# A recommendation tower on one core: layers 1 and 2 of the last unit, tile by tile in 128-column matmuls

## The chip, the core and the metric
One core of a Trainium2 chip. The metric is the device time of one launch in microseconds (us), the median of several runs. A profile of one further execution is read for the reasons; in it, times are us from the span's start unless marked ns.

## What is computed
The reference gathers 26 embedding vectors of 128 numbers for each of 2048 samples, puts them beside a dense vector, takes the dot products of all 351 pairs of the 27 vectors, and sends the dense vector, the pairs, and the dense vector again through three layers:

```python
combined = jnp.concatenate([dense_output[:, None, :], embeddings], axis=1)   # 2048 x 27 x 128
interactions = jnp.einsum('bfd,bgd->bfg', combined, combined)
interactions_flat = interactions[:, iu, ju]                                   # 351 pairs
z = jnp.concatenate([dense_output, interactions_flat], axis=1)
h = jnp.concatenate([z, r_dense_output], axis=1)                              # 607
h = jnp.maximum(h @ W_top1 + b_top1, 0.0)                                     # 512
h = jnp.maximum(h @ W_top2 + b_top2, 0.0)                                     # 256
y = h @ W_top3                                                                # 1
```

## The kernel before
The samples are worked through in U = 8 units of N = 256, each of two tiles of 128 samples. Ten small tables are looked up on TensorE with one-hot matmuls (`look_up`), sixteen are gathered by GpSimd's indirect DMAs into `emb` and turned on TensorE (`turn`); all vectors lie turned in `embT`. `grams` takes the dot products of each sample's vectors with each other into `gp`, and ScalarE copies them to `gram` (`gram_out`). To bring the pairs onto the partitions, SP writes `gram` to a scratch tensor in DRAM (`write_gram`) and reads it back in 15 DMAs into `pairs` (`read_pairs`; `READS` holds them in order, five for each of ZC = 3 chunks of 117 rows; the last chunk has one more row of ones for the bias).

The matmuls of layers 1 and 2 are in fp32r, and for exactness each operand is cut into a high and a low part. The high part is a conversion, the low part is the source minus the high part. `three` then issues three matmuls for one product: high x high, high x low, low x high. Every matmul has its own weights of 128 columns, the moving operand is the samples.

Each engine's program is written out by hand in its own order, and engines are tied by semaphores only. In the last unit there is no next unit's work to fill waits with, and it has an order of its own. SP writes and reads scratch by tile: `write_last(0)`, 15 reads of tile 0 (`read_last`, L182), `write_last(1)` (L264, L265), and then 8 of tile 1's 15 reads, while ScalarE issues the other 7 after `cut_tile_0`. The pairs are cut by ScalarE (high part) and VectorE (low part): those of tile 0 in one operation each (`cut_tile_0`, L528 and L417, where L470 is the helper `copy`), those of tile 1 by chunk (`cut_tile_1`, L532 and L422). TensorE, after the grams and layer 3 of the unit before (L750), does `last_dense` (L685: 4 blocks of 128 outputs, 3 matmuls each, the part of layer 1 that the dense vector gives), then `keep_busy` (L691: 54 transposes of the identity, whose result nobody reads), then `last_tower` (L698): layer 1 over the pairs, 3 chunks x 4 blocks x 3 matmuls; layer 2, 4 x 2 x 3 matmuls; layer 3. All of layers 1 and 2 here have 256 columns, both tiles at once. Between layers 1 and 2, ScalarE makes `h_hi` (L537) and VectorE `h_lo` (L428) of each of four blocks; after layer 2 ScalarE makes `h2` (L540); after layer 3 it copies `y` and issues the output's DMA. Layer 1 goes to the banks `op` and `tp` (`last_1`), layer 2 to `gp` (`last_2`), layer 3 to `wp` (`last_3`).

Of the kernel before, what the change touches and what calls it, by code (L numbers as in the profile page):

```python
# [5 lines left out]
TILE, TILES, QUADS = 128, 2, 4  # L6
# [4 lines left out]
def dlrm_tower_kernel(nc, dense, ids, ids_hot, tables, tables_hot, w_top1, b_top1, w_top2, b_top2, w_top3, scratch, out):  # L11

    fp32 = mybir.dt.float32
    fp32r = mybir.dt.float32r
    i32 = mybir.dt.int32
    ALU = mybir.AluOpType
    ACT = mybir.ActivationFunctionType

    P = 128
# [39 lines left out]
    with ctx:  # L59
# [302 lines left out]
        last_2 = gp  # L362
        last_3 = wp

        def of_tile(a, chunks, t):

            return a[0:ZP + 1, chunks, :].rearrange("p c (j t q) -> p (c j) t q", j=J, t=TILES)[:, :, t, :]

        def chunk_rows(c):
            return slice(0, ZP + (c == ZC - 1))  # L370
# [2 lines left out]
        def _(dve):  # L373
# [41 lines left out]
            def cut_tile_0():  # L415
                dve.wait_ge(pairs_hi_done, U)
                nc.vector.tensor_tensor(of_tile(pairs_lo, slice(0, ZC), 0), of_tile(pairs, slice(0, ZC), 0),  # L417
                                        of_tile(pairs_hi, slice(0, ZC), 0).bitcast(fp32), ALU.subtract)

            def cut_tile_1(c):  # L420
                dve.wait_ge(pairs_hi_done, U + c + 1)
                nc.vector.tensor_tensor(of_tile(pairs_lo, slice(c, c + 1), 1), of_tile(pairs, slice(c, c + 1), 1),  # L422
                                        of_tile(pairs_hi, slice(c, c + 1), 1).bitcast(fp32), ALU.subtract
                                        ).then_inc(pairs_cut, 1)
# [20 lines left out]
            for u in range(U):  # L445
                if u:
                    cut_h(u - 1, 0)
                    cut_h(u - 1, 1)
                cut_dense(u)
                if u + 1 == U:  # L450
                    cut_tile_0()
                    for c in range(ZC):
                        cut_tile_1(c)
                    for m in range(M1):
                        cut_last_h(m)
                    break
                for k in range(NX):
                    if k + 2 < NX:
                        make_hot(u + 1, k + 2)
                    else:  # L460
                        make_hot(u + 2, k + 2 - NX)
                    if u == 0 and k in PIECE_AFTER:
                        cut_piece(PIECE_AFTER[k])
                    if k == PAIRS_AFTER:
                        cut_pairs(u)

        @block.scalar
        def _(act):
            def copy(dst, src):
                return nc.scalar.activation(dst, src, ACT.Copy)  # L470
# [54 lines left out]
            def cut_tile_0():  # L525
                for c in range(ZC):
                    act.wait_ge(s_pairs[c], U * READS_OF[c] * 16)
                copy(of_tile(pairs_hi, slice(0, ZC), 0), of_tile(pairs, slice(0, ZC), 0)).then_inc(pairs_hi_done, 1)  # L528

            def cut_tile_1(c):  # L530
                act.wait_ge(s_pairs_tile_1[c], READS_OF[c] * 16)
                copy(of_tile(pairs_hi, slice(c, c + 1), 1), of_tile(pairs, slice(c, c + 1), 1)).then_inc(pairs_hi_done, 1)  # L532
# [43 lines left out]
            for u in range(U):  # L576
                if u + 1 == U:
                    gram_out(u, 0, 0)
                    hidden_1(u - 1, 0)
                    gram_out(u, 0, 1)  # L580
                    hidden_1(u - 1, 1)
                    gram_out(u, 1, 0)
                    hidden_2(u - 1)
                    gram_out(u, 1, 1)
                    result(u - 1)
                    cut_tile_0()
                    act.wait_ge(s_scratch, (U + 1) * 32)
                    for read in READS[1::2]:
                        read_last(act, read, 1, s_pairs_tile_1[read[3]])
                    for c in range(ZC):  # L590
                        cut_tile_1(c)
                    break
                gram_out(u, 0, 0)
                if u:
# [35 lines left out]
        def _(pe):  # L630
# [54 lines left out]
            def last_dense():  # L685
                pe.wait_ge(dense_cut, U)
                for m in range(M1):
                    cols = slice(m * P, (m + 1) * P)
                    three(last_1[m][:, 0:N], wd_hi[:, cols], wd_lo[:, cols], dense_hi[:, :], dense_lo[:, :], True, False)

            def keep_busy():  # L691

# [2 lines left out]
                for i in range(WARM):  # L695
                    nc.tensor.transpose(gp[i % 2][:, 0:P], ident[:, :], ident[:, :])  # L696

            def last_tower():  # L698
                for c in range(ZC):
                    pe.wait_ge(pairs_cut, U + c)  # L700
                    rows = chunk_rows(c)
                    for m in range(M1):
                        cols = slice(m * P, (m + 1) * P)
                        last = three(last_1[m][:, 0:N], wz_hi[rows, c, cols], wz_lo[rows, c, cols],
                                     pairs_hi[rows, c, :], pairs_lo[rows, c, :], False, c == ZC - 1)
                        if c == ZC - 1:
                            last.then_inc(l1_full, 1)
                for k in range(M1):
                    pe.wait_ge(h_cut, 2 * (U - 1) + k + 1)
                    for a in range(M2):  # L710
                        cols = slice(a * P, (a + 1) * P)
                        last = three(last_2[a][:, 0:N], w2_hi[:, k, cols], w2_lo[:, k, cols], h_hi[:, k, :], h_lo[:, k, :],
                                     k == 0, k == M1 - 1)
# [46 lines left out]
            for u in range(U):  # L760
                if u + 1 == U:
# [101 lines left out]
```

## Time and profile before

| | |
|---|---|
| median of 3 runs | 382.24 us (382.03 to 386.71) |
| the profiled execution, its own time | 385.22 us |
| its span (first to last instruction) | 383.4 us |
| mean granted clock of TensorE | 0.968 of full speed |
| PE busy | 335.4 us (87%) |
| ACT busy | 213.8 us (56%) |
| DVE busy | 187.9 us (49%) |
| POOL busy | 257.1 us (67%) |

PE is TensorE's matmuls and PEld its weight loads, DVE is VectorE, ACT ScalarE, POOL GpSimd; SPq and ACTq are the DMAs that SyncE and ScalarE issue. The busy times are of the whole span, while the change lies in the last 20 us. A matmul's shown duration is its latency; matmuls overlap, so the pace of a row of them is read from start to start.

### The profile page before, as it was taken

The page shows a single profiled execution, that of the slowest core. Times are in us where ns is not written, and L with a number is a line of the kernel's source. Part 1 is how long each engine was busy: PE and PEld are TensorE (multiplying, and loading weights), DVE is VectorE, ACT ScalarE, POOL GpSimd, SP SyncE. Part 2 cuts the span into 40 slices and gives each one's busy share as a digit, 9 for nine tenths or more (in the row PEclk, how much of TensorE's full clock was granted, in tenths as well). Part 3 has the DMA queues.
Part 4 walks back from the last instruction along what each step waited for, and adds up shares of the span by engine and source line. Part 5 has one row for each costly group of instructions (what it writes and reads, how often), then busy time and mean ns, then how long its engine had stood idle before and what let it go on. Part 6 is the DMA issues. An engine that isn't in the chain of part 4 may idle for free.

```text
span 383.4 us, 14519 instructions
## 1 busy us (share of the span) xinstructions
PE 335.4 (87%) x6326; PEld 320.7 (84%) x6326; DVE 187.9 (49%) x703; ACT 213.8 (56%) x304; POOL 257.1 (67%) x264
## 2 busy tenths in 40 slices
PE   0766786787899999999899979999999999999797
PEld 0655775687889988999789979999899988999797
DVE  0859542457514872178317842287238741771111
ACT  3278433656437853588238832687358833884222
POOL 5878777777777777777777777777777777720000
PEclk9999987688999999999999998999999999999999
DMA  7995752663425432456326531554235522610230
GB/s 190 242 239 160 198 169 66 226 204 91 110 68 194 118 128 87 149 149 155 86 67 213 150 111 54 188 145 128 79 125 163 163 61 74 209 37 3 84 98 1
DMA packets 34950, 49.66 MB, mean 130 GB/s; under 512 B 19845, under 2 KB 21765, under 8 KB 34887
## 3 DMA queue, kind: packets, MB, share of 16 engines
q1 hardware_dynamic: 25804, 31.84, 27.6%
q0 software_dynamic: 8192, 16.79, 16.3%
q8 instruction: 50, 0.82, 0.9%
q10 hardware_dynamic: 891, 0.10, 0.2%
q14 instruction: 13, 0.11, 0.1%
HBM read 38.21 MB, written 10.49 MB: 127 GB/s over the span
## 4 chain that ended last, share of the span: by engine, by line
PE 61%; POOL 21%; issue 10%; DMA 4%; SPq 1%; DVE 1%; ACT 1%
PE op L639 26%; POOL emb L343 21%; PE wp L648 15%; PE gp L668 10%; PE tp L657 5%; DMA idx_hot<-in_ids_hot 3%; PE gp L696 2%; PE wp L750 1%; DMA emb<-in_tbl,idx 1%; SPq L217 1%; DVE hot L384 0%; DVE tab_lo L389 0%; PE op L681 0%; PE wp L720 0%; PE gp L681 0%
## 5 line engine op out<-in xcount | busy, mean ns | idle before, releaser
L343 POOL DMA_INDIRECT emb<-in_tbl,idx x256 | 256.3, 1001 | 80.2 <-issue 77.1
L639 PE MATMUL op<-hot,tab_hi 125*128 125x256 f32 x640 | 170.8, 302 | 30.0 <-DVE hot L384 26.9
L384 DVE TENSOR_SCALAR hot<-idx_hot 125x256 fp32r<-125x256 f32 x640 | 148.3, 303 | 75.6 <-PE op L639 64.1
L639 PE MATMUL op<-hot,tab_lo 125*128 125x256 f32 x640 | 164.2, 292 | 0.3 <-issue 0.3
L639 PEld LDWEIGHTS op<-hot,tab_hi 125*128 125x128 f32 x640 | 127.6, 199 | 33.3 <-DVE hot L384 17.1
L639 PEld LDWEIGHTS op<-hot,tab_lo 125*128 125x128 f32 x640 | 127.9, 200 | 0.5 <-issue 0.5
L470 ACT ACTIVATE embT<-tp 128x512 f32<-128x512 f32 x64 | 83.4, 1307 | 0.6 <-PE tp L657 0.6
L470 ACT ACTIVATE embT<-op 128x256 f32<-128x256 f32 x80 | 55.5, 694 | 29.4 <-PE op L639 27.1
L668 PE MATMUL gp<-embT 128*32 128x27 f32 x4096 | 54.4, 196 | 13.8 <-issue 9.7
L668 PEld LDWEIGHTS gp<-embT 128*32 128x32 f32 x4096 | 45.8, 110 | 23.4 <-issue 19.1
L470 ACT ACTIVATE gram<-gp 128x432 f32<-128x432 f32 x32 | 30.3, 948 | 61.9 <-PE gp L668 61.9
L657 PE MATMUL tp<-ident,emb 128*128 128x128 f32 x256 | 39.0, 276 | 0.7 <-DMA emb<-in_tbl,idx 0.7
L403 DVE SCALAR_TENSOR_TENSOR h_lo<-wp,h_hi 128x512 fp32r<-128x512 f32 x14 | 9.7, 692 | 60.0 <-ACT h_hi L549 43.7
L477 ACT ACTIVATE idx_hot<-idx_hot,less_row 125x512 f32<-125x512 int32 x40 | 27.6, 690 | 12.3 <-DMA idx_hot<-in_ids_hot 12.3
L657 PEld LDWEIGHTS tp<-ident,emb 128*128 128x128 f32 x256 | 30.2, 142 | 0.9 <-DMA emb<-in_tbl,idx 0.9
L648 PE MATMUL wp<-pairs_lo,wz_hi 117*128 117x256 f32 (+1 forms) x84 | 24.2, 288 | 0.5 <-issue 0.5
L648 PE MATMUL wp<-pairs_hi,wz_hi 117*128 117x256 f32 (+1 forms) x84 | 24.2, 288 | 0.0
L648 PE MATMUL wp<-pairs_hi,wz_lo 117*128 117x256 f32 (+1 forms) x84 | 24.0, 286 | 0.0
L549 ACT ACTIVATE h_hi<-wp 128x512 fp32r<-128x512 f32 x14 | 8.4, 598 | 27.7 <-PE wp L648 27.7
L648 PEld LDWEIGHTS wp<-pairs_hi,wz_lo 117*128 117x128 f32 (+1 forms) x84 | 16.4, 195 | 0.6 <-issue 0.6
L648 PEld LDWEIGHTS wp<-pairs_lo,wz_hi 117*128 117x128 f32 (+1 forms) x84 | 16.6, 198 | 0.0
L648 PEld LDWEIGHTS wp<-pairs_hi,wz_hi 117*128 117x128 f32 (+1 forms) x84 | 16.4, 195 | 0.0
(90 smaller groups left out, 257.3 us busy)
## 6 DMA issues: line engine op xcount, KB each, us to landing
idx_hot<-in_ids_hot SPq DMA_DIRECT2D x40, 256.0 KB, 3.8
scratch<-gram SPq DMA_DIRECT2D x7, 864.0 KB
emb<-in_tbl,idx POOLq DMA_INDIRECT x256
scratch<-gram SPq DMA_DIRECT2D x7, 416.0 KB
spare<-scratch SPq DMA_DIRECT2D x77, 27.0 KB
emb<-in_tbl SPq DMA_DIRECT2D x4, 448.0 KB
gram<-in_tbl SPq DMA_DIRECT2D x3, 448.0 KB
spare<-in_tbl SPq DMA_DIRECT2D x3, 448.0 KB
```

The source lines that it names most:

```text
L217: sp.dma_start(stage[s][part, :], rows[part, :]).then_inc(s_stage[s], 16)
L343: nc.gpsimd.indirect_dma_start(emb[t][:, f, :], None, tables[f], bass.IndirectOffsetOnAxis(ap=idx[:, u * TILES + t, f:f + 1], axis=0),).th ...
L384: last = nc.vector.tensor_scalar(hot[n % 2][:, c, :], ids_of, float(c), None, ALU.is_equal)
L403: nc.vector.scalar_tensor_tensor(flat(h_lo[:, half, :]), wp[a][:, :], 0.0, flat(h_hi[:, half, :]).bitcast(fp32), ALU.max, ALU.subtract).th ...
L470: return nc.scalar.activation(dst, src, ACT.Copy)
L477: nc.scalar.activation(ids_of, ids_of.bitcast(i32), ACT.Identity, bias=less_row[0:VP, :]).then_inc(idx_float, 1)
L549: nc.scalar.activation(flat(h_hi[:, half, :]), wp[a][:, :], ACT.Relu).then_inc(h_hi_done, 1)
L639: last = nc.tensor.matmul(op[n % 2][:, 0:N], part_of[:, k, c, :], hot[n % 2][:, c, :], start=(c == 0 and part_of is tab_hi), stop=(c == VC ...
L648: last = nc.tensor.matmul(o, w, x, start=(i == 0), stop=(i == len(all_) - 1))
L657: last = nc.tensor.transpose(tp[n % 2][:, i * P:(i + 1) * P], emb[t][:, f, :], ident[:, :])
L668: last = nc.tensor.matmul(gp[b][32 * j:32 * j + 32, q * F:(q + 1) * F], embT[:, t, at:at + 32], embT[:, t, at:at + F], start=True, stop=True)
L696: nc.tensor.transpose(gp[i % 2][:, 0:P], ident[:, :], ident[:, :])
```

## The change
Layers 1 and 2 of the last unit are done once for each tile, in matmuls of 128 columns, and tile 0's come ahead of tile 1's. Operands and results are addressed by tile (`tile_of`), and `pairs_hi` and `pairs_lo` of the last unit are now laid out by tile, so that `by_quads` and `of_tile` map between the two layouts. TensorE's order is: `last_dense(0)`, 14 transposes where there were 54, layer 1 of tile 0, layer 2 of tile 0, `last_dense(1)`, layer 1 of tile 1, layer 2 of tile 1, and layer 3 as before. Tile 0's pairs are cut by chunk as well. VectorE makes both parts of h for tile 0 (the high part from PSUM in a tensor_scalar with the maximum with 0); ScalarE makes tile 1's high part, and h2 of both tiles. VectorE's order is tile 0's cuts, tile 0's h, tile 1's cuts, tile 1's h. SP's program is not touched.

```diff
-        WARM = 54
+        WARM = 14
@@ VectorE
-            def cut_last_h(m):
-                dve.wait_ge(h_hi_done, 2 * (U - 1) + m + 1)
-                nc.vector.scalar_tensor_tensor(h_lo[:, m, :], last_1[m][:, 0:N], 0.0, h_hi[:, m, :].bitcast(fp32),
-                                               ALU.max, ALU.subtract).then_inc(h_cut, 1)
+            def cut_last_h(t, m):
+                n = 2 * (U - 1) + t * M1 + m + 1
+                if t == 0:
+                    dve.wait_ge(l1_full, n)
+                    nc.vector.tensor_scalar(h_hi[:, m, tile_of(t)], last_1[m][:, tile_of(t)], 0.0, None, ALU.max
+                                            ).then_inc(h_hi_done, 1)
+                dve.wait_ge(h_hi_done, n)
+                nc.vector.scalar_tensor_tensor(h_lo[:, m, tile_of(t)], last_1[m][:, tile_of(t)], 0.0,
+                                               h_hi[:, m, tile_of(t)].bitcast(fp32), ALU.max, ALU.subtract).then_inc(h_cut, 1)
@@
-                    cut_tile_0()
-                    for c in range(ZC):
-                        cut_tile_1(c)
-                    for m in range(M1):
-                        cut_last_h(m)
+                    for t in range(TILES):
+                        for c in range(ZC):
+                            cut_tile(t, c)
+                        for m in range(M1):
+                            cut_last_h(t, m)
@@ ScalarE
+            def last_h2(t):
+                for a in range(M2):
+                    act.wait_ge(l2_full, U + t * M2 + a)
+                    nc.scalar.activation(of_tile(h2[:, a, :], t), by_quads(last_2[a][:, tile_of(t)]), ACT.Relu, bias=b2[:, a:a + 1]
+                                         ).then_inc(h2_done, 1)
 
             def last_tower():
+                last_h2(0)
                 for m in range(M1):
-                    act.wait_ge(l1_full, 2 * (U - 1) + m + 1)
-                    nc.scalar.activation(h_hi[:, m, :], last_1[m][:, 0:N], ACT.Relu).then_inc(h_hi_done, 1)
-                for a in range(M2):
-                    act.wait_ge(l2_full, U + a)
-                    nc.scalar.activation(h2[:, a, :], last_2[a][:, 0:N], ACT.Relu, bias=b2[:, a:a + 1]).then_inc(h2_done, 1)
+                    act.wait_ge(l1_full, 2 * (U - 1) + M1 + m + 1)
+                    nc.scalar.activation(h_hi[:, m, tile_of(1)], last_1[m][:, tile_of(1)], ACT.Relu).then_inc(h_hi_done, 1)
+                last_h2(1)
@@ TensorE
-            def last_tower():
+            def last_layer_1(t):
                 for c in range(ZC):
-                    pe.wait_ge(pairs_cut, U + c)
+                    pe.wait_ge(pairs_cut, U + t * ZC + c)
                     rows = chunk_rows(c)
                     for m in range(M1):
                         cols = slice(m * P, (m + 1) * P)
-                        last = three(last_1[m][:, 0:N], wz_hi[rows, c, cols], wz_lo[rows, c, cols],
-                                     pairs_hi[rows, c, :], pairs_lo[rows, c, :], False, c == ZC - 1)
+                        last = three(last_1[m][:, tile_of(t)], wz_hi[rows, c, cols], wz_lo[rows, c, cols],
+                                     pairs_hi[rows, c, tile_of(t)], pairs_lo[rows, c, tile_of(t)], False, c == ZC - 1)
                         if c == ZC - 1:
                             last.then_inc(l1_full, 1)
+
+            def last_layer_2(t):
                 for k in range(M1):
-                    pe.wait_ge(h_cut, 2 * (U - 1) + k + 1)
+                    pe.wait_ge(h_cut, 2 * (U - 1) + t * M1 + k + 1)
...
+            def last_tower():
+                last_layer_1(0)
+                last_layer_2(0)
+                last_dense(1)
+                last_layer_1(1)
+                last_layer_2(1)
                 pe.wait_ge(y_done, U - 1)
                 for k in range(M2):
-                    pe.wait_ge(h2_done, (U - 1) * M2 + k + 1)
+                    pe.wait_ge(h2_done, (U - 1) * M2 + M2 + k + 1)
@@
-                    last_dense()
+                    last_dense(0)
                     keep_busy()
```

## Rows read from the trace of the kernel before

**Rows 1.** The page: busy tenths and TensorE's clock in 40 slices.
```profile
PE   0766786787899999999899979999999999999797
POOL 5878777777777777777777777777777777720000
PEclk9999987688999999999999998999999999999999
```

**Rows 2.** Chain that ended last, from 363 us: start us, us, what.
```profile
365.41 0.23 PE op L681
365.64 0.12 PE op L682
...
366.90 5.89 PE gp L696 x54
372.80 0.12 PE op L681
...
376.88 0.11 PE tp L683
377.00 0.30 PE gp L681
377.30 0.12 PE gp L682
...
379.47 0.13 PE gp L683
```

**Rows 3.** Windows, PE alone: stretch, its us, busy (instructions), clock, DMA share, GB/s.
```profile
366.70:372.50 5.80, 5.80 (x55) 1.00 0.43 119
372.50:376.80 4.30, 4.30 (x39) 1.00 0.02 4
376.90:379.90 3.00, 3.00 (x25) 1.00 0.00 0
```

**Rows 4.** TensorE: the first line groups (busy us, mean ns), the others are the timeline.
```profile
L750 PE MATMUL wp<-w,spare 128*128 128x1 f32 x8 | 1.1, 253 | 0.0
...
364.35 1.05 PE L750 MATMUL wp<-w,spare 128*128 128x1 f32 x8
365.27 0.37 PE L681 MATMUL op<-dense_hi,wd_hi 128*128 128x256 f32 x1
372.55 0.36 PE L681 MATMUL op<-pairs_hi,wz_hi 117*128 117x256 f32 x1
376.72 0.28 PE L683 MATMUL tp<-pairs_hi,wz_lo 118*128 118x256 f32 x1
376.91 0.39 PE L681 MATMUL gp<-h_hi,w_hi 128*128 128x256 f32 x1
379.65 0.28 PE L683 MATMUL gp<-h_hi,w_lo 128*128 128x256 f32 x1
```

**Rows 5.** Timeline of ScalarE, then VectorE: start us, us, what [idle before, releaser].
```profile
366.79 0.52 ACT L470 ACTIVATE pairs_hi<-spare 118x384 fp32r<-118x384 f32 x1 [1.18 <-DMA spare<-scratch]
368.51 3.17 ACTq L182 DMA_DIRECT2D spare<-scratch  x7
371.81 0.31 ACT L470 ACTIVATE pairs_hi<-spare 118x128 fp32r<-118x128 f32 x1 [4.49 <-DMA spare<-scratch]
...
358.01 0.69 DVE L403 SCALAR_TENSOR_TENSOR h_lo<-wp,h_hi 128x512 fp32r<-128x512 f32 x1 [4.26 <-ACT h_hi L549]
358.62 0.28 DVE L411 CAST dense_hi<-denseT 128x256 fp32r<-128x256 f32 x1
358.94 0.43 DVE L413 TENSOR_TENSOR dense_lo<-denseT,dense_hi 128x256 fp32r<-128x256 f32 x1
367.35 0.56 DVE L417 TENSOR_TENSOR pairs_lo<-spare,pairs_hi 118x384 fp32r<-118x384 f32 x1 [7.98 <-ACT pairs_hi L470]
373.92 0.29 DVE L422 TENSOR_TENSOR pairs_lo<-spare,pairs_hi 118x128 fp32r<-118x128 f32 x1 [0.40 <-ACT pairs_hi L470]
```

**Rows 6.** Line groups by form, 365 to 384 us: busy us, mean ns, idle before.
```profile
L537 ACT ACTIVATE h_hi<-op 128x256 fp32r<-128x256 f32 x2 | 0.7, 384 | 2.1 <-PE op L683 2.1
L428 DVE SCALAR_TENSOR_TENSOR h_lo<-op,h_hi 128x256 fp32r<-128x256 f32 x2 | 0.8, 424 | 2.2 <-ACT h_hi L537 2.2
```

**Rows 7.** The page, part 5, ScalarE's h_hi of the earlier units.
```profile
L549 ACT ACTIVATE h_hi<-wp 128x512 fp32r<-128x512 f32 x14 | 8.4, 598 | 27.7 <-PE wp L648 27.7
```

More of the change, by code:

```diff
@@ L363, in dlrm_tower_kernel, with tile_of, by_quads, of_tile @@
         last_3 = wp
-        def of_tile(a, chunks, t):
-            return a[0:ZP + 1, chunks, :].rearrange("p c (j t q) -> p (c j) t q", j=J, t=TILES)[:, :, t, :]
+        def tile_of(t):
+            return slice(t * P, (t + 1) * P)
+        def by_quads(a):
+            return a.rearrange("p (j q) -> p j q", q=Q)
+        def of_tile(a, t):
+            return a.rearrange("p (j t q) -> p j t q", j=J, t=TILES)[:, :, t, :]
         def chunk_rows(c):
@@ L413, in cut_dense, with cut_tile @@
                 nc.vector.tensor_tensor(dense_lo[:, :], src, dense_hi[:, :].bitcast(fp32), ALU.subtract).then_inc(dense_cut, 1)
[L415 to L423, printed above, removed]
-                                        ).then_inc(pairs_cut, 1)
-            def cut_last_h(m):
-                dve.wait_ge(h_hi_done, 2 * (U - 1) + m + 1)
-                nc.vector.scalar_tensor_tensor(h_lo[:, m, :], last_1[m][:, 0:N], 0.0, h_hi[:, m, :].bitcast(fp32),
-                                               ALU.max, ALU.subtract).then_inc(h_cut, 1)
+            def cut_tile(t, c):
+                dve.wait_ge(pairs_hi_done, U + t * ZC + c)
+                nc.vector.tensor_tensor(by_quads(pairs_lo[0:ZP + 1, c, tile_of(t)]), of_tile(pairs[0:ZP + 1, c, :], t),
+                                        by_quads(pairs_hi[0:ZP + 1, c, tile_of(t)]).bitcast(fp32), ALU.subtract
+                                        ).then_inc(pairs_cut, 1)
+            def cut_last_h(t, m):
[7 more added lines that the diff above has]
+                                               h_hi[:, m, tile_of(t)].bitcast(fp32), ALU.max, ALU.subtract).then_inc(h_cut, 1)
             def cut_pairs(u):
@@ L523, in cut_pairs, with cut_tile @@
                 copy(flat(pairs_hi[:, :, :]), flat(pairs[0:ZP + 1, :, :])).then_inc(pairs_hi_done, 1)
-            def cut_tile_0():
-                for c in range(ZC):
+            def cut_tile(t, c):
+                if t == 0:
                     act.wait_ge(s_pairs[c], U * READS_OF[c] * 16)
[L528 to L532, printed above, removed]
+                else:
+                    act.wait_ge(s_pairs_tile_1[c], READS_OF[c] * 16)
+                copy(by_quads(pairs_hi[0:ZP + 1, c, tile_of(t)]), of_tile(pairs[0:ZP + 1, c, :], t)).then_inc(pairs_hi_done, 1)
+            def last_h2(t):
[3 more added lines that the diff above has]
+                                         ).then_inc(h2_done, 1)
             def last_tower():
+                last_h2(0)
                 for m in range(M1):
-                    act.wait_ge(l1_full, 2 * (U - 1) + m + 1)
-                    nc.scalar.activation(h_hi[:, m, :], last_1[m][:, 0:N], ACT.Relu).then_inc(h_hi_done, 1)
-                for a in range(M2):
-                    act.wait_ge(l2_full, U + a)
-                    nc.scalar.activation(h2[:, a, :], last_2[a][:, 0:N], ACT.Relu, bias=b2[:, a:a + 1]).then_inc(h2_done, 1)
+                    act.wait_ge(l1_full, 2 * (U - 1) + M1 + m + 1)
+                    nc.scalar.activation(h_hi[:, m, tile_of(1)], last_1[m][:, tile_of(1)], ACT.Relu).then_inc(h_hi_done, 1)
+                last_h2(1)
                 for i in range(TILES):
@@ L585, in _ @@
                     result(u - 1)
-                    cut_tile_0()
+                    for c in range(ZC):
+                        cut_tile(0, c)
                     act.wait_ge(s_scratch, (U + 1) * 32)
@@ L590, in _ @@
                     for c in range(ZC):
-                        cut_tile_1(c)
+                        cut_tile(1, c)
                     break
@@ L683, in three, with last_dense @@
                 return nc.tensor.matmul(o, w_lo, x_hi, start=False, stop=final)
-            def last_dense():
-                pe.wait_ge(dense_cut, U)
+            def last_dense(t):
+                if t == 0:
+                    pe.wait_ge(dense_cut, U)
                 for m in range(M1):
                     cols = slice(m * P, (m + 1) * P)
-                    three(last_1[m][:, 0:N], wd_hi[:, cols], wd_lo[:, cols], dense_hi[:, :], dense_lo[:, :], True, False)
+                    three(by_quads(last_1[m][:, tile_of(t)]), wd_hi[:, cols], wd_lo[:, cols],
+                          of_tile(dense_hi[:, :], t), of_tile(dense_lo[:, :], t), True, False)
             def keep_busy():
@@ L703, in last_tower @@
                         cols = slice(m * P, (m + 1) * P)
[L704 to L705 removed]
+                        last = three(last_1[m][:, tile_of(t)], wz_hi[rows, c, cols], wz_lo[rows, c, cols],
+                                     pairs_hi[rows, c, tile_of(t)], pairs_lo[rows, c, tile_of(t)], False, c == ZC - 1)
                         if c == ZC - 1:
                             last.then_inc(l1_full, 1)
+            def last_layer_2(t):
                 for k in range(M1):
[L709 removed]
+                    pe.wait_ge(h_cut, 2 * (U - 1) + t * M1 + k + 1)
                     for a in range(M2):
                         cols = slice(a * P, (a + 1) * P)
[L712 to L713 removed]
+                        last = three(last_2[a][:, tile_of(t)], w2_hi[:, k, cols], w2_lo[:, k, cols],
+                                     h_hi[:, k, tile_of(t)], h_lo[:, k, tile_of(t)], k == 0, k == M1 - 1)
                         if k == M1 - 1:
                             last.then_inc(l2_full, 1)
+            def last_tower():
[4 more added lines that the diff above has]
+                last_layer_2(1)
                 pe.wait_ge(y_done, U - 1)
                 for k in range(M2):
[L718 removed]
+                    pe.wait_ge(h2_done, (U - 1) * M2 + M2 + k + 1)
                     for i in range(TILES):
```

## The prediction
> **What bounds the kernel now.** The change touches only the last unit's end, so the page is read for one thing: is TensorE ever slowed or idle where the edit lands? Over the span PE is busy 87%, the granted clock is full in the late slices, and POOL is done well before [rows 1]. All gathers are over, so nothing before 365 us moves, and what counts is the tail. The chain of waits, in order of time from 365.4 us, is TensorE throughout: the last unit's dense products, then 54 dummy transposes for 5.89 us, then layers 1 and 2 of both tiles (60 matmuls, each 256 columns wide), then ScalarE's h2, layer 3, and the output [rows 2]. The windows say the clock is 1.00 in each of those stages [rows 3]. So the end is set by the number of instructions in TensorE's queue after 365.27 us times the pace of one, as long as their inputs are there.
>
> Are they? The timeline of the other engines tells it [rows 5]. Tile 0's pairs are complete at 366.77 us (ScalarE starts on them at 366.79), cut by 367.91. Tile 1's pairs come by chunk: ScalarE begins the first at 371.81 and VectorE ends the last of the three at 373.92 + 0.29 = 374.21 us. TensorE begins layer 1 at 372.55, right behind the last transpose; the first cut is ready at about 371.81 + 0.31 + 0.03 + 0.29 = 372.44 [rows 4, 5]. In the kernel before the wait of 5.8 us is filled with transposes that compute nothing; after it, 4.2 us for layer 1 and 2.7 us for layer 2 are real work. The idea of the change is that half of this real work goes where the transposes are.
>
> **The term that decides: the pace of a 128-column matmul.** The number of matmuls doesn't halve when the columns do, it doubles. Before: 12 dense + 36 + 24 = 72, each 256 columns. After: 144, each 128 columns, with the same 128-column weight load in front of each. The only gain per tile is what a matmul saves by streaming half the columns. Start to start, the 256-column ones take (376.88 - 372.80) / 35 = 0.117 us in layer 1 and (379.47 - 377.30) / 19 = 0.114 us in layer 2 [rows 2]. What do narrower ones take? The transposes have a 128 x 128 moving operand and a 128-column weight load each: 5.89 / 54 = 0.109 us [rows 2]. Layer 3 of the unit before has one moving column: 8 records in 1.05 us, each 0.253 us long, so start to start (1.05 - 0.25) / 7 = 0.114 us [rows 4]. From 256 columns to 128 to 1 the pace stays between 0.109 and 0.117 us. What these rows share is a load of 128 weight columns of 4 bytes per matmul, so I read the load as the floor. A 128-column fp32r matmul stands in no row; the bounds are 0.109 us (transposes) and 0.117 us (the same type, wider), and I take 0.112 us, nearer to the transposes, which have the same moving width.
>
> The Trainium skill (TensorE: Matmul & The Clock Gate, section LDWEIGHTS) states that a weight load takes its columns over 1.2 GHz, 107 ns for 128, and the transposes' 0.109 us agrees. The same page (Back-to-back issue gap) gives a measured 81 ns per matmul for pairs of load and matmul at 128 columns; by it, with the steps below and 0.081 us in place of 0.112, the time would be 381.7 us where mine is 385.3. The 54 transposes at 0.109 us speak against it here, and that page's Fast Weight Load, which it says isn't on for FP32, may be the difference.
>
> **The sum, step by step** (p = 0.112 us).
> Dense, tile 0: the queue starts at 365.27 us, as before [rows 4]; its first matmul takes about 0.1 us more than the pace (0.23 against 0.12 [rows 2]). 365.37 + 12 x 0.112 = 366.71.
> Dummies: 14 x 0.109 = 1.53, to 368.24. Forty transposes less is 4.36 us taken out of TensorE's queue.
> Tile 0's cuts are now three on ScalarE and three on VectorE instead of one each. Chunks 0 and 1 were issued earlier in SP's 15 reads and are cut while the last read is on its way; of chunk 2 the sizes are those of a tile-1 cut, 0.31 and 0.29: 366.79 + 0.31 + 0.05 + 0.29 = 367.44 us, 0.8 us ahead of its use. The cost is nothing; its cover is the dummies. If they were gone it would cost up to those 0.8 us. ScalarE is free at 367.1 and issues its 7 reads at 368.51 as before, when the scratch write has landed. So neither SP's nor ScalarE's queue is touched, and tile 1's reads land when they did.
> Layer 1, tile 0: 36 x 0.112 = 4.03, to 372.27.
> h of tile 0: both parts now on VectorE. m = 0 is complete at 368.24 + 26 x 0.112 + 0.27 = 371.42. A step is a tensor_scalar from PSUM, which no row shows; by the CAST of 256 columns (0.28 us, an upper bound for half the columns, though from SBUF) I take 0.28, with 0.15 and 0.40 as ends. Then a scalar_tensor_tensor: 0.69 at 512 columns [rows 5] and 0.42 at 256 [rows 6], so about 0.29 at 128. With 0.04 us between two dependent VectorE operations (358.62 + 0.28 to 358.94), a step is 0.65 us and the fourth is ready at 371.48 + 4 x 0.65 = 374.08. TensorE would ask for it at 372.27 + 18 x 0.112 = 374.29. No stall, by 0.2 us; at 0.40 us for the new operation the fourth is ready at 374.56 and costs 0.3.
> Layer 2, tile 0: 24 x 0.112 = 2.69, to 374.96.
> Dense, tile 1: 12 x 0.112 = 1.34, to 376.30. VectorE reaches tile 1's cuts only behind the h of tile 0, at 374.08; three at 0.33 us end at 375.1, later than before (374.21) but 1.2 us ahead of TensorE. This is the one place where work queued behind a new wait is delayed, and TensorE is later still.
> Layer 1, tile 1: 4.03, to 380.33, where layer 1 of both tiles used to end at 376.72 + 0.11 = 376.83 [rows 4]. h of this tile: 128-column ACTIVATEs (0.384 mean at 256 columns [rows 6] and 0.598 at 512 [rows 7], so about 0.28) and the 0.29 us of VectorE; m = 0 is done by 380.2, so no stall, which saves the stall of before (376.91 - 376.83 = 0.08).
> Layer 2, tile 1: 2.69, last start 382.91 us against 379.65 [rows 4]: +3.26 us.
> Behind it: h2 of the other tile is already made, so ScalarE's two h2 operations are 128 wide instead of 256; about 0.1 to 0.2 us less before layer 3, whose 8 records, the two copies and the output DMA are unchanged. Last: +3.26 - 0.15 = +3.1 us.
>
> In one line: 72 more matmuls at 0.112 (8.06 us), less 40 transposes (4.36 us), less 72 x 0.005 us because those that were there also become narrow (0.36) and 0.25 us of small stalls and narrower h2. The cover had room for only 4.4 us of work, and splitting the products makes 8.
>
> The profiled execution took 385.22 us with a span of 383.4; by this sum it would be 388.3. Against the median of the runs, 382.24 us, it is 385.3 us. At p = 0.109 it is 0.4 us less, at 0.117 it is 0.7 us more; so +2.7 to +3.8 us, and +4.2 with a VectorE stall: 384.9 to 386.5 us.
>
> **The rivals.**
> *The half-wide matmuls are really cheaper, and the kernel gets faster.* Place: every one of the 144 matmuls. The queue is 365.37 + 1.53 + 144 p, and it equals the old end (379.65 + 0.11) when p = 0.089 us; from there down the change pays. If the time goes with the columns, p = 0.058: layer 1 of tile 0 then ends at 369.7, VectorE's four h steps (369.4 + 2.6) set layer 2's end at 372.4, dense ends at 373.1, layer 1 of tile 1 waits for its last chunk (374.21 + 0.3) and ends at 375.2, h by 376.5, the last layer-2 matmul starts at 376.85: -2.8 us, with h2 -2.95, 379.3 us. For it: the 256-column pace of 0.114 to 0.117 is also just what 256 columns at 2.4 GHz need (0.107), so in those rows the columns could be the bound. Against it: transposes of 128 columns at 0.109 and single columns at 0.114. The Trainium skill's 81 ns (TensorE: Matmul & The Clock Gate, Back-to-back issue gap) falls into this case. Chance 0.15.
> *The narrow fp32r matmul is worse than the wide.* No row has fp32r with fewer than 256 moving columns, and plain fp32 matmuls show as two records each (layer 3: 4 matmuls, 8 records [rows 4]). If the narrow form ran like plain fp32, one would take 2 x 0.114 = 0.228 us: 132 x 0.228 = 30.1, from 365.37 + 2.74 + 1.53 = 369.64 to 399.7; +19.9 us, with h2 402 us. Against it: type and instruction are as in the wide form, and transposes of 4-byte data at 128 columns don't double. Chance 0.15.
> *VectorE's double work on tile 0's h sets the pace of layer 2.* At 0.85 us a step the fourth is ready at 374.88 instead of 374.29, +0.6 us: 385.9, and with p at its upper end 386.5. The rows of VectorE (0.28, 0.42) speak against more. Chance 0.10.
>
> **How the numbers follow.** Forecast 0.60, rivals 0.15, 0.15, 0.10. The likeliest case gives 385.3 us. Its own range with the VectorE case is 384.9 to 386.5; the runs shown spread more to the slow side (382.03 to 386.71), so I take the upper end as 387.5. Below, the range goes to 381.0, which takes in two thirds of the cheaper-matmul case (p from 0.089 to about 0.075); left out are its far end (0.05) and the costly case (0.15), 0.20. A difference of 2%, 7.6 us, is about what a measurement of this kernel can tell from no change. The forecast, the VectorE case and the cheaper one (at most -3 us) are all within it; only the costly one is over: slower 0.15, faster 0.01, same 0.84.
>
> **What would show it.** In the profile after: start to start of the 128-column matmuls (0.112, or 0.058, or 0.228); 14 transposes ending near 368.2 us; layer 1 of tile 1 ending near 380.3 us with no PE idle before it and clock 1.00; VectorE's tile-0 h done before TensorE's fourth step; tile 1's reads issued at 368.5 us as before. I am wrong if the pace isn't in 0.109 to 0.117, or if TensorE idles between the tiles.

## The result, and the profile after

| | before | after |
|---|---|---|
| median of 20 runs each | 386.19 us (381.86 to 389.91) | 389.1 us (384.75 to 393.24) |
| ratio, 95% interval | | 1.0092 (1.0061 to 1.0122) |
| the profiled execution, its own time; span | 385.22; 383.4 us | 390.87; 389.1 us |
| start of the last unit's first dense matmul (A) | 365.27 us | 367.88 us |
| start of the last layer-2 matmul (B) | 379.65 us | 385.38 us |
| issue of the output's DMA (C) | 381.50 us | 387.14 us |
| B - A | 14.38 us | 17.50 us |
| C - A | 16.23 us | 19.26 us |

The changed kernel is slower by 0.9%, some 3.5 us. The ratio compares only executions within 1.5% of the fastest of their kernel, so it isn't the ratio of the two medians. The two profiled executions lie 5.65 us apart: 3.1 us of that lie between A and B, the stretch that was edited; A itself is 2.6 us later, in a part of the program that the diff doesn't touch. C - A is up by 3.03 us.

The chain of waits of the changed kernel, in order of time (start us, us, what), at the places where one stage gives way to the next:

```profile
368.02 0.17 PE op L693
...
369.42 1.55 PE gp L710 x14
370.97 0.06 PE op L693
...
374.94 0.11 PE gp L693
...
377.62 0.11 PE op L693
...
378.96 0.11 PE op L693
...
382.98 0.11 PE gp L693
...
385.22 0.12 PE gp L695
```

TensorE is the chain from A to B, as in [rows 2], now with seven stages: dense of tile 0 (1.40 us), dummies (1.55), layer 1 of tile 0 (3.97), its layer 2 (2.68), dense of tile 1 (1.34), layer 1 of tile 1 (4.02), its layer 2. Layer 1 of one tile alone takes (382.98 - 378.96) = 4.02 us, while in [rows 2] both tiles together took 377.00 - 372.80 = 4.20. The windows of the same kernel (stretch, its us, busy (count) of PE, PEld, DVE, ACT, POOL, clock, DMA share, GB/s) answer to [rows 3]:

```profile
369.30:370.90 1.60, 1.60 (x18) 1.60 (x16) 0.00 (x0) 0.00 (x0) 0.00 (x0) 1.00 0.78 304
370.90:374.90 4.00, 4.00 (x39) 4.00 (x37) 0.86 (x4) 0.46 (x2) 0.00 (x0) 1.00 0.27 41
374.90:377.60 2.70, 2.70 (x27) 2.70 (x26) 1.78 (x8) 0.75 (x3) 0.00 (x0) 1.00 0.06 12
377.60:378.90 1.30, 1.30 (x14) 1.30 (x13) 0.00 (x0) 0.43 (x2) 0.00 (x0) 1.00 0.00 0
378.90:382.90 4.00, 4.00 (x38) 4.00 (x38) 0.53 (x2) 0.77 (x3) 0.00 (x0) 1.00 0.00 0
382.90:385.60 2.70, 2.70 (x25) 2.62 (x24) 0.63 (x3) 0.57 (x3) 0.00 (x0) 1.00 0.00 0
```

No idle time and a clock of 1.00 in every stage. The timeline of VectorE shows tile 0's h and, behind it, tile 1's cuts (start us, us, what, idle before and releaser; answers to [rows 5]):

```profile
373.98 0.29 DVE L433 TENSOR_SCALAR h_hi<-op 128x128 fp32r<-128x128 f32 x1 [4.82 <-PE op L695]
374.30 0.29 DVE L436 SCALAR_TENSOR_TENSOR h_lo<-op,h_hi 128x128 fp32r<-128x128 f32 x1
374.51 0.28 DVE L433 TENSOR_SCALAR h_hi<-op 128x128 fp32r<-128x128 f32 x1
...
375.86 0.29 DVE L436 SCALAR_TENSOR_TENSOR h_lo<-tp,h_hi 128x128 fp32r<-128x128 f32 x1
376.07 0.68 DVE L425 TENSOR_TENSOR pairs_lo<-spare,pairs_hi 118x128 fp32r<-118x128 f32 x3
```

The cuts of tile 1 end at 376.75, 2.2 us before TensorE wants them at 378.96.

### The profile page after: what moved, and what is told of

Its sections match the earlier page's. It is cut to its first block, busy times and chain, and to the rows that moved or that the text cites. A ratio compares the mean times of both kernels' runs of the same rounds, so it can differ in the third digit from the quotient of the medians.

```text
span 389.1 us, 14596 instructions
## 1 busy us (share of the span) xinstructions
PE 338.0 (87%) x6358; PEld 323.1 (83%) x6358; DVE 190.2 (49%) x713; ACT 214.9 (55%) x308; POOL 257.0 (66%) x264
## 4 chain that ended last, share of the span: by engine, by line
PE 40%; POOL 37%; issue 13%; DMA 6%; SPq 1%; DVE 1%; ACT 1%
POOL emb L343 37%; PE op L651 16%; PE wp L660 9%; PE gp L680 6%; DMA idx_hot<-in_ids_hot 3%; PE tp L669 3%; DMA emb<-in_tbl,idx 3%; PE wp L773 1%; SPq L217 1%; PE op L693 0%; PE tp L694 0%; PE op L695 0%; PE tp L693 0%; PE tp L695 0%; PE op L694 0%
## 5 line engine op out<-in xcount | busy, mean ns | idle before, releaser
L669 PE MATMUL tp<-ident,emb 128*128 128x128 f32 x256 | 40.1, 282 | 6.0 <-DMA emb<-in_tbl,idx 5.9
L660 PE MATMUL wp<-h_hi,w_hi 128*128 128x256 f32 x56 | 16.3, 291 | 0.0
```

Source lines behind the costliest of these rows:

```text
L660: last = nc.tensor.matmul(o, w, x, start=(i == 0), stop=(i == len(all_) - 1))
L669: last = nc.tensor.transpose(tp[n % 2][:, i * P:(i + 1) * P], emb[t][:, f, :], ident[:, :])
```

## The experiments

The theory: the end of this kernel is the number of TensorE instructions behind A times 0.11 us, because each loads 128 weight columns, and inputs are never late. The rivals are a cost per instruction that has nothing to do with the load, a cost of fp32r under 256 columns, waits that the dummies covered, and, for the part ahead of A, that the end of the program varies as well. The numbers are B - A, or C - A where the last layers were changed, and the ratio to the kernel before with its 95% interval where runs were timed against it.

**No dummies.**
```diff
-        WARM = 14
+        WARM = 0
```


> The changed kernel without its 14 dummy transposes, nothing else. I read one stretch: from the start of the last unit's first dense matmul to the start of its last layer-2 matmul (14.38 us before the change, 385.38 - 367.88 = 17.50 after it). Theory (the end is the number of TensorE instructions times 0.11 us, inputs never late): 14 x 0.11 = 1.5 us less, stretch 16.0 us, no idle time, and 1.6 us over the kernel before (ratio 1.004). Rival (tile 0's cuts or VectorE's h were what TensorE waited for, covered by the dummies): the stretch stays above 16.8 us and idle time appears ahead of layer 1 or layer 2 of tile 0.

B - A = 383.74 - 367.73 = 16.01 us, 1.49 under the changed kernel; ratio 1.0046 (0.9993 to 1.01). Nothing fell idle ahead of layers 1 and 2. The 14 transposes hid nothing, they were pure delay; the rival of a covered wait is out. The last cut of tile 0 ended only at 370.09 us, 1.0 us after layer 1 had begun at 369.11, but the last chunk's first matmul starts at 371.79. The runs alone don't tell this kernel from the one before or from the changed one, since the interval holds 1 and 1.0092; the stretch in the profile does.

**28 more dummies in the kernel before.** The change adds 72 matmuls and takes 40 transposes away, 32 instructions more. The 72 matmuls that were there also get some 0.005 us quicker each, and 28 transposes of 0.109 us come to the same 3.05 us.
```diff
-        WARM = 54
+        WARM = 82
```


> The kernel before with 82 dummy transposes in place of 54: layers 1 and 2 stay 256 wide. The change as a mere count of instructions: 28 more of 0.109 us. Theory: +3.05 us, stretch 17.4 us, ratio 1.008, indistinguishable from the change. Rival (the change costs through something else, such as the order of the engines or the split h): this kernel's stretch would have to differ from 17.5 us by over 0.5 us.

B - A = 385.17 - 367.75 = 17.42 us against 17.50 of the changed kernel, ratio 1.0112 (1.0071 to 1.0154), which holds the 1.0092 of the change. The whole diff costs what 28 empty instructions cost. Their number was chosen to match, so this doesn't show by itself what the diff costs it with; it shows that instructions added to TensorE's queue lengthen the end one for one, and that nothing is left over for the order of the engines or the split h.

**Only layer 1 split.** Tile 0's layer 1 and tile 1's dense part lie in the wait, layer 2 is whole again, and the dummies are gone.
```diff
-        WARM = 14
+        WARM = 0
...
                 last_layer_1(0)
-                last_layer_2(0)
                 last_dense(1)
                 last_layer_1(1)
-                last_layer_2(1)
+                last_layer_2()
```


> Only layer 1 by tile, layer 2 again in 24 matmuls of 256 columns for both tiles; dense of tile 1 and layer 1 of tile 0 lie in the wait for tile 1's pairs, no dummies. All the work that splitting adds (48 matmuls) then replaces dummies, and behind tile 1's first cut stand 36 + 24 matmuls as before the change. Theory (count times pace): 36 x 0.111 + 24 x 0.115 behind the cut, stretch 13.9 to 14.2 us, that is 0.2 to 0.5 us under the kernel before, ratio 0.999, not a gain that can be measured. Rival (half-wide matmuls save their columns): layer 1 of tile 1 would take 2.1 us instead of 4.0 and the stretch 12.4 us.

B - A = 379.99 - 365.99 = 14.00 us, 0.38 under the kernel before; ratio 1.0011 (0.9975 to 1.0047), no difference that can be measured. All that splitting adds has its room in the wait here, and still almost nothing is gained, since behind tile 1's first cut stand as many matmuls as ever. So the overflow of 3 us is what makes the change slower, and the nearly equal price of a half-wide matmul is why even a split that fits into the wait gains only 0.4 us.

**The pace by itself.** In place of the 54 transposes of the kernel before:
```diff
-                for i in range(WARM):
-                    nc.tensor.transpose(gp[i % 2][:, 0:P], ident[:, :], ident[:, :])
+                wide = flat(h_hi[:, 0:2, :])
+                for i in range(12):
+                    nc.tensor.matmul(gp[i % 2][:, 0:256], w2_hi[:, i % 4, 0:P], wide[:, 0:256], start=True, stop=True)
+                for i in range(12):
+                    nc.tensor.matmul(gp[i % 2][:, 0:P], w2_hi[:, i % 4, 0:P], wide[:, 0:P], start=True, stop=True)
...
+                for i in range(12):
+                    nc.tensor.matmul(gp[i % 2][0:64, 0:P], w2_hi[:, i % 4, 0:64], wide[:, 0:P], start=True, stop=True)
```


> The kernel before with its 54 dummy transposes replaced by groups of fp32r matmuls on data that is there, whose results nobody reads: 12 each of 256, 128 and 64 moving columns with 128 weight columns; 12 each of 128 and 64 moving columns with 64 weight columns; 8 of 512 moving columns with 128 weight columns; 12 with samples as weights and 256 columns of the layer-2 weights moving; 6 of plain fp32, 128 x 128. Theory (the load of the weight columns is a floor): start to start 0.115, 0.111, 0.111 us; then 0.055 to 0.065 for 64 weight columns at 128 moving (columns and load are equal there) and at 64; 0.215 at 512; 0.115. Rival (the floor is one of each instruction, whatever it loads): 0.11 us also with 64 weight columns. Second rival (fp32r has its own penalty under 256 columns): 128 columns well over 0.115. Plain fp32 at 128 x 128: 0.22 us each if two loads set it, up to twice that if its columns go through more passes.

The timeline of TensorE in this kernel (start us, us, what; shapes are rows * weight columns, then rows x moving columns):

```profile
363.06 1.58 PE L697 MATMUL gp<-h_hi,w_hi 128*128 128x256 f32 x12
364.47 1.45 PE L699 MATMUL gp<-h_hi,w_hi 128*128 128x128 f32 x12
365.76 1.47 PE L701 MATMUL gp<-h_hi,w_hi 128*128 128x64 f32 x12
367.07 0.91 PE L703 MATMUL gp<-h_hi,w_hi 128*64 128x128 f32 x12
367.81 0.83 PE L705 MATMUL gp<-h_hi,w_hi 128*64 128x64 f32 x12
368.48 2.10 PE L707 MATMUL gp<-h_hi,w_hi 128*128 128x512 f32 x8
370.42 1.58 PE L709 MATMUL gp<-w_hi,h_hi 128*128 128x256 f32 x12
371.84 1.50 PE L711 MATMUL gp<-ident 128*128 128x128 f32 x12
373.09 0.36 PE L681 MATMUL op<-pairs_hi,wz_hi 117*128 117x256 f32 x1
```

From the start of one group to that of the next, divided by the matmuls, the rows give 0.118, 0.108 and 0.109 us for the first three groups. But the second matmul of a group starts nearer to the first, or further from it, than the rest do: 0.060 us in the group of 128 moving columns, 0.316 us in that of 512. The steady pace is the distance of the single starts in the trace from the second matmul on:

| weight columns | moving columns | us from start to start |
|---|---|---|
| 128 | 512 | 0.233 |
| 128 | 256 | 0.118 |
| 128 | 128 | 0.112 |
| 128 | 64 | 0.112 |
| 64 | 128 | 0.059 |
| 64 | 64 | 0.058 |

With samples as weights and 256 columns moving it is 0.118 as well. A plain fp32 matmul of 128 x 128 shows as two records 0.111 us apart, 0.222 us in all, as was expected; the 0.233 at 512 is above the 0.215 that was expected. Halving the moving columns from 128 to 64 changes nothing, halving the weight columns halves the time. That is the floor of the theory, shown by itself: the load sets it and not the instruction. From 256 to 512 moving columns the time doubles, so there the columns are the bound, and a width beyond 256 gains nothing per column. The penalty of fp32r under 256 columns doesn't exist here.

**The kernel before, twice more.**


> The kernel before, unchanged, profiled once more, to see how far its own times move ahead of the changed part. Theory (the absolute time of a run is set by the part ahead of the last dense matmuls, the end is rigid): the first dense matmul of the last unit starts anywhere between 361 and 368 us, the stretch from there to the last layer-2 matmul is 14.4 us within 0.1. Rival (the end varies too, for example with the DRAM round trip): the stretch differs from 14.38 us by over 0.3 us.

> The same again: start of the last unit's first dense matmul anywhere from 361 to 368 us, the stretch to the last layer-2 matmul 14.4 us within 0.1; by the rival over 0.3 us away from it.

A = 363.43 us, B - A = 377.88 - 363.43 = 14.45; and A = 364.80, B - A = 379.18 - 364.80 = 14.38. The executions took 383.46 and 384.75 us, that is A + 20.03 and A + 19.95; the first profile, A + 19.95. So the end of the kernel is rigid within 0.1 us, and its time differs from run to run by what comes ahead of A. The median of 3 runs, 382.24 us, then stands for an A of about 362.3 us, that of 20 runs, 386.19 us, for 366.2. Over all profiles of this study A lies between 361.56 us (the kernel with the groups of the pace) and 367.88 us. What moves it isn't settled; in the first profile TensorE waited 0.7 us for the gathers in all, in that of the changed kernel 5.9 us:

```profile
PE tp L657 <- DMA emb<-in_tbl,idx: 0.7, 1, 0.7
PE tp L669 <- DMA emb<-in_tbl,idx: 5.9, 5, 2.8
```

(The waits by pair, before and after: us in total, times, longest.) The gathers alone don't order the runs: the kernel with the earliest A, 361.56 us, waited 3.4 us for them. Its mean granted clock up to A was 0.99, where the kernel before and the changed one, in their first profiles, both had 0.97.

**Layer 2 with its operands exchanged.** If the load of 128 columns is the price, a matmul should carry as many moving columns as it can. Here h of one tile (128 samples) is the weight, and all 256 columns of the layer-2 weights move: 12 matmuls a tile, whatever the split. Layer 2 of both tiles stands behind layer 1 of tile 1.
```diff
+            def last_bias():
+                for i in range(TILES):
+                    nc.tensor.matmul(last_2[i][:, 0:H2], one_r, row_b2_hi, start=True, stop=False)
+                    nc.tensor.matmul(last_2[i][:, 0:H2], one_r, row_b2_lo, start=False, stop=False)
...
+                    x_hi, x_lo = h_hi[:, k, tile_of(t)], h_lo[:, k, tile_of(t)]
+                    nc.tensor.matmul(o, x_hi, w2_hi[:, k, :], start=False, stop=False)
+                    nc.tensor.matmul(o, x_lo, w2_hi[:, k, :], start=False, stop=False)
+                    last = nc.tensor.matmul(o, x_hi, w2_lo[:, k, :], start=False, stop=k == M1 - 1)
...
+                        nc.vector.scalar_tensor_tensor(junk[i], last_2[i][:, 0:H2], 0.0, w3_all[:, :], ALU.max, ALU.mult,
+                                                       accum_out=y[:, at:at + 1]).then_inc(y_done, 1)
```


> Layer 1 by tile as in the run that split layer 1 only, and the last unit's layer 2 with its operands exchanged: 128 samples of h are the weight columns, all 256 columns of the layer-2 weights move. A tile then takes 12 matmuls of 256 columns, not 24 of 128, so splitting costs nothing; b2 comes in as two matmuls with a row of ones per tile, and relu, w3 and the sum are one VectorE operation a tile, in place of h2, layer 3 and the copies of y. I read the stretch from the start of the last unit's first dense matmul to the issue of the output's DMA: 381.50 - 365.27 = 16.23 us before the change, 387.14 - 367.88 = 19.26 us after it. Theory: behind tile 1's first cut 36 x 0.111 + 24 x 0.117, then 0.3 + 0.45 us of VectorE: 15.0 us, 1.2 us under the kernel before, ratio 0.997, and 4.2 us under the changed kernel. Rival (the new VectorE operation with its sum is slow, or the rows of ones cost more than the 0.1 us that they would be late): 16 us or more.

C - A = 384.66 - 363.16 = 21.50 us, ratio 1.0105 (1.0062 to 1.0147): 5.3 us more than the kernel before where 1.2 less was expected, and for neither of the reasons that were written down. The windows tell it (columns as above):

```profile
364.50:368.60 4.10, 4.10 (x38) 4.08 (x37) 1.08 (x5) 0.29 (x1) 0.00 (x0) 1.00 0.45 145
368.60:369.20 0.60, 0.60 (x6) 0.53 (x4) 0.56 (x3) 0.00 (x0) 0.00 (x0) 1.00 0.47 70
369.20:369.90 0.70, 0.70 (x7) 0.58 (x6) 0.67 (x4) 0.31 (x1) 0.00 (x0) 1.00 0.32 48
369.90:370.10 0.20, 0.20 (x4) 0.20 (x3) 0.20 (x2) 0.16 (x1) 0.00 (x0) 0.78 0.46 71
370.10:371.30 1.20, 1.20 (x7) 1.20 (x7) 0.33 (x2) 0.46 (x2) 0.00 (x0) 0.50 0.08 12
...
380.00:383.40 3.40, 3.40 (x18) 3.40 (x18) 0.43 (x2) 0.00 (x0) 0.00 (x0) 0.50 0.00 0
383.40:384.20 0.80, 0.76 (x5) 0.55 (x4) 0.01 (x1) 0.00 (x0) 0.00 (x0) 0.83 0.00 0
```

TensorE's clock falls from 2.4 to 1.2 GHz at 370.0 us and stays there for 13.6 us, though the windows have the engine busy all along. Just ahead of it stand the four bias matmuls, of one row each (timeline of TensorE):

```profile
368.44 0.28 PE L708 MATMUL tp<-pairs_hi,wz_lo 118*128 118x128 f32 x1
368.65 0.38 PE L743 MATMUL gp<-hot 1*128 1x256 f32 x1
368.87 0.28 PE L744 MATMUL gp<-hot 1*128 1x256 f32 x1
368.99 0.28 PE L743 MATMUL gp<-hot 1*128 1x256 f32 x1
369.11 0.28 PE L744 MATMUL gp<-hot 1*128 1x256 f32 x1
369.32 0.33 PE L706 MATMUL op<-dense_hi,wd_hi 128*128 128x128 f32 x1
369.48 0.28 PE L707 MATMUL op<-dense_lo,wd_hi 128*128 128x128 f32 x1
...
369.93 0.32 PE L708 MATMUL op<-dense_hi,wd_lo 128*128 128x128 f32 x1
370.04 0.42 PE L706 MATMUL tp<-dense_hi,wd_hi 128*128 128x128 f32 x1
370.26 0.42 PE L707 MATMUL tp<-dense_lo,wd_hi 128*128 128x128 f32 x1
```

At 1.2 GHz the 128-column matmul goes at 370.26 - 370.04 = 0.22 us.

**The same with full rows in the bias matmuls.** All rows but the first have zero weights, so the sum is the same.
```diff
-        row_b2_hi, row_b2_lo, one_r = (hot[0][0:1, i, 0:n] for i, n in ((0, H2), (1, H2), (2, P)))
+        row_b2_hi, row_b2_lo, one_r = (hot[0][:, i, 0:n] for i, n in ((0, H2), (1, H2), (2, P)))
...
-                    nc.vector.tensor_scalar(one_r, row_b2[:, 0:P], 0.0, 1.0, ALU.mult, ALU.add)
+                    nc.vector.tensor_scalar(one_r, w3_all[0:VP, 0:P], 0.0, None, ALU.mult).then_inc(rows_hi_done, 1)
...
+                    nc.vector.tensor_scalar(one_r[0:1], row_b2[:, 0:P], 0.0, 1.0, ALU.mult, ALU.add)
```


> The kernel with the exchanged layer 2, of which TensorE's granted clock fell from 1.00 to 0.50 at about 370.0 us, 1.4 us after its four bias matmuls, which have one row (1x128 weights, 1x256 moving), with TensorE busy all the while. Here these four matmuls have 125 rows, of which all but the first have zero weights; their count, columns and place are the same. Theory (the one-row matmuls made the clock fall): the clock stays 1.00 to the end of layer 2, the stretch from the first dense matmul to the issue of the output is 15.2 us against 16.23 of the kernel before, ratio 0.997. Rival (the clock falls through something else there: the small waits for VectorE between the dense matmuls, or the place in the program): the clock falls again at about the same place and the stretch is 19 us or more, ratio 1.01.

The clock stays at 1.00 (its windows, columns as above):

```profile
371.60:373.70 2.10, 2.10 (x21) 2.10 (x20) 1.96 (x9) 0.42 (x2) 0.00 (x0) 1.00 0.37 56
373.70:377.80 4.10, 4.10 (x39) 4.10 (x39) 0.92 (x4) 1.01 (x4) 0.00 (x0) 1.00 0.07 11
377.80:381.00 3.20, 3.20 (x28) 3.08 (x27) 1.35 (x6) 0.61 (x3) 0.00 (x0) 1.00 0.00 0
```

C - A = 381.59 - 366.81 = 14.78 us: 1.45 under the kernel before, 4.48 under the changed one, 6.7 under the same program with one-row matmuls. The ratio to the kernel before is 0.9967 (0.9932 to 1.0002). So it is clearly better than the changed kernel and, by its profile, better than the one before; the runs alone nearly say so and not quite. The interval doesn't overlap with that of the kernel with one-row matmuls (1.0062 to 1.0147), so what the fall of the clock costs is no accident of the one profiled execution.

The 1.45 us are not what the orientation of layer 2 saves. B - A is 380.81 - 366.81 = 14.00 us, the same as with layer 1 alone split, so 0.38 us come from that split. The other 1.07 us stand behind B, where C - B is 0.78 us and was 1.85: with samples on the partitions, one VectorE operation a tile replaces h2, layer 3 and the copies of y.

**One-row matmuls in the kernel before.** Behind the 16th dummy, 4 in the one kernel and 16 in the other, in place of as many dummies:
```diff
+                    if i == 15:
+                        for k in range(16):
+                            nc.tensor.matmul(gp[k % 2][:, 0:H2], h_hi[0:1, 0, 0:P], w2_hi[0:1, k % 4, :], start=True, stop=True)
```


> The kernel before with 4 of its 54 dummy transposes replaced, behind the 16th, by 4 fp32r matmuls of one row (1x128 weights, 1x256 moving). Theory (four one-row matmuls are enough to make the clock fall): clock 0.50 from about 1 us behind them for some us, the stretch to the last layer-2 matmul well over 14.4 us, up to 21. Rival (it takes the other things that the kernel with exchanged layer 2 has there): clock 1.00 throughout, 14.4 us.

> The same with 16 one-row matmuls in place of 16 transposes. Theory (one-row matmuls count little towards the activity that holds the clock, and more of them do it surely): clock 0.50 behind them, stretch well over 14.4 us. Rival (rows don't matter): clock 1.00 throughout and 14.4 us.

With four the clock stays 1.00 and B - A = 379.71 - 364.97 = 14.74 us: the expectation that four are enough was wrong in this place. Nearly all of the 0.36 us over 14.38 stand at the two ends of the four: going in, the starts lie 0.20 and 0.23 us apart, coming out 0.21 and 0.17, where transposes lie 0.109 apart. The window behind the four, which start at 368.28 us:

```profile
368.90:370.50 1.60, 1.60 (x15) 1.56 (x15) 0.00 (x0) 0.00 (x0) 0.00 (x0) 1.00 0.34 54
```

With sixteen it falls, and the stretch is 382.58 - 366.15 = 16.43 us. The windows of the kernel with sixteen (the one-row matmuls start at 369.46 us and end by 371.6):

```profile
369.50:371.40 1.90, 1.90 (x17) 1.90 (x16) 0.00 (x0) 0.00 (x0) 0.00 (x0) 1.00 0.20 33
371.90:373.00 1.10, 1.10 (x9) 1.10 (x8) 0.00 (x0) 0.10 (x1) 0.00 (x0) 0.67 0.29 43
373.00:374.00 1.00, 1.00 (x7) 1.00 (x6) 0.41 (x2) 0.52 (x2) 0.00 (x0) 0.50 0.31 47
375.00:376.00 1.00, 1.00 (x7) 1.00 (x7) 0.00 (x0) 0.00 (x0) 0.00 (x0) 0.66 0.00 0
```

So one-row matmuls can lower the clock with no idle time in the trace: it fell with four in one kernel and with sixteen in another, and it stayed up when the four had 125 rows. How many it takes isn't settled. Small gaps beside them don't explain why four were enough in the one place and not in the other. In the kernel with exchanged layer 2 the starts lie 0.21 and 0.22 us apart going in and 0.21 and 0.16 coming out, as with the four that lowered nothing, and no dense matmul of tile 1 behind them was held up. In the kernel with layer 1 alone split those dense matmuls were held up by VectorE three times, with starts 0.17, 0.25 and 0.25 us apart, and its clock stayed at 1.00. What stands around the four and when they come differ between the two places; neither was tried apart, and each of these kernels was profiled once.

## Why the prediction was right and where it was wrong

**Wrong: the time that the difference was added to.** The text put it so: "Against the median of the runs, 382.24 us, it is 385.3 us", with an upper end of 387.5. The measured 389.1 us lies outside. The term that was mis-sized is the start, A. Three runs with a median of 382.24 and one of them at 386.71 were taken as the kernel's time; 20 runs of the same kernel have a median of 386.19 us, 3.95 us more, while the runs of the kernel before in the three profiles show the part behind A to be constant within 0.1 us. The warning was in the text itself, in two numbers: the profiled execution took 385.22 us, and the runs reached 386.71. The range took in the bounds of the edit carefully and those of the base hardly: the upper end was moved by 1.0 us, from 386.5 to 387.5, where the base was off by 3.95. With the base of 20 runs the same working gives 386.19 + 3.1 = 389.3 us. What moves A, and so why the first runs lay low, stays open.

**The difference.** Forecast +3.1 us on 382.24, a ratio of 1.008; measured 1.0092 (1.0061 to 1.0122). By steps, against the changed kernel's profile:
- The pace, the term that decides. 0.112 us was taken from transposes and single columns; layer 1 of tile 1 goes at (382.87 - 378.96) / 35 = 0.112. The argument behind it, that the weight load is the floor, was only read from like rows then; the groups with 64 weight columns show it now (0.058 us against 0.112).
- From A to B: 17.50 us against 382.91 - 365.27 = 17.64 in the forecast.
- No stall between tile 0's layers: right, with more room than thought. A VectorE step of the two operations takes 374.51 - 373.98 = 0.53 us, where 0.65 was taken: the second of a pair starts 0.21 us ahead of the next pair, less than its own 0.29, so operations overlap at their ends. The tensor_scalar from PSUM at 128 columns takes 0.28 to 0.29 us, where 0.28 was taken from a conversion of twice the width.
- Tile 0's cuts: chunks 0 and 1 were to be cut while the last read was on its way. In this execution all three were done in one row from 368.12 us, behind ScalarE's last copies. The prediction held that without the dummies they would cost up to 0.8 us. That was wrong, since it took the last chunk to be needed where layer 1 begins, and it is needed only 24 matmuls later. Without dummies the last cut ended 1.0 us after layer 1 had begun, and nothing waited.
- Behind B: 387.14 - 385.38 = 1.76 us against 1.85 before, 0.09 less where 0.15 was said.

**The rivals.** Cheaper half-wide matmuls: out, with 0.112 us. The Trainium skill (TensorE: Matmul & The Clock Gate, section Back-to-back issue gap) gives 81 ns per pair of load and matmul at 128 moving columns. The trace doesn't agree for 4-byte weights, with 0.112 us. The same page's section LDWEIGHTS has a load take its columns over 1.2 GHz, by which an estimate is 107 ns for 128 columns and 53 ns for 64. This trace agrees within 5 ns, with 0.112 and 0.058 us. The narrow fp32r matmul that costs 0.228 us: out; a plain fp32 matmul does take about that, 0.222. VectorE as the bound of layer 2: out, by 0.53 us a step.

## What to carry to other kernels

Before work is split so that half of it can be moved into a wait, ask what each instruction pays for being there: with 4-byte weights a TensorE matmul of 128 or 64 moving columns still pays for its 128-column load, so two halves of 0.112 us cost nearly two wholes of 0.118. The wait has a size, 5.8 us here, and what is put in must be counted against it, since all that overflows is on the path. Then look at what stands behind the last matmul: exchanging the operands of layer 2 made the matmuls no cheaper here, but it put the samples on the partitions, so that one VectorE operation a tile ends the program, and that gave 1.07 of the 1.45 us gained.

And when a time is forecast and not only a difference, look at how far the runs of the kernel before lie apart before anything else: here that was more than the whole effect.

## What the runs showed of the hardware

- TensorE's clock fell from 1.00 to 0.50 behind matmuls of one row, with no idle time in the trace: behind four of them in one kernel, at a cost of 6.7 us, and behind sixteen in another, but not behind four in a third. The same four matmuls padded to 125 rows with zero weights left it at 1.00.
- Going into a group of one-row matmuls and coming out of it, two starts each lie about 0.2 us apart, 0.36 us more in all.
- With 128 weight columns of 4 bytes, 512 moving columns take 0.233 us, 256 take 0.118, and 128 or 64 take 0.112.
- A VectorE scalar_tensor_tensor of 128x256 from PSUM that also sums into a column takes 0.42 us, and a further record of 0.08 us starts 0.35 us behind its start:

```profile
381.12 0.42 DVE L488 SCALAR_TENSOR_TENSOR spare<-gp,more 128x256 f32<-128x256 f32 x1 [0.98 <-PE gp L754]
381.47 0.08 DVE L488 DVE_READ_ACCUMULATOR spare<-gp,more 128x1 f32 x1
```

(VectorE's timeline in the kernel with full rows.) It replaces two ScalarE operations, eight records of layer 3 and two copies: from B to C 381.59 - 380.81 = 0.78 us where it was 1.85.
